# Attention transposes in step 3 with the projection a batch later, and one exponential over both banks of transposed scores for each pair of heads

## The chip, the cores and the metric

The kernel runs on one core of a Trainium2 chip. The metric is the device time of one execution in microseconds (us); less is better. The core's engines work side by side, each on its own list of instructions, and wait for one another through semaphores: TensorE (PE in the profile; PEld is its weight load), VectorE (DVE), ScalarE (ACT), GpSimd (POOL) and SyncE (SP), which starts most DMAs.

## The reference

One transformer block with a conditioned layer norm, in float32, for 16 batches of 256 tokens of 256 features, with 16 heads of 16 features and an MLP of 1024.

```python
h = _adaln(x, t_vec, Wss1, bss1)
qkv = _linear(h, Wqkv, bqkv).reshape(B, L, 3, nh, hd)
q = qkv[:, :, 0].transpose(0, 2, 1, 3)
k = qkv[:, :, 1].transpose(0, 2, 1, 3)
v = qkv[:, :, 2].transpose(0, 2, 1, 3)
scores = jnp.einsum('bhqd,bhkd->bhqk', q, k) / jnp.sqrt(jnp.asarray(hd, x.dtype))
scores = scores + attn_mask + attn_bias
scores = jnp.where(key_padding_mask[:, None, None, :], big_neg, scores)
w = jax.nn.softmax(scores, axis=-1)
attn_out = jnp.einsum('bhqk,bhkd->bhqd', w, v)
attn_out = attn_out.transpose(0, 2, 1, 3).reshape(B, L, H)
x = x + _linear(attn_out, Wproj, bproj)
h2 = _adaln(x, t_vec, Wss2, bss2)
m = _linear(jax.nn.gelu(_linear(h2, Wmlp1, bmlp1), approximate=False), Wmlp2, bmlp2)
return x + m
```

`_adaln` normalizes each token, scales it by 1 + s and adds a shift; s and shift come from the batch's condition vector.

## The kernel before

**Staging.** Attention runs first, over the 16 batches; the MLP follows, over the same 16 batches (`chunk` c). Each engine has its own function `batch(b, ...)`, written by hand, and a loop over the middle batches; what each engine does in which order is only what these functions say. A batch has eight steps `s`, one for each pair of heads. Inside a step an engine does the pair's part of attention, and the `if s == ...` lines put other work of this or a neighbouring batch there. The flags `prev`, `prev2`, `nxt`, `nxt2`, ... leave work out at both ends.

**A pair of heads.** In step s TensorE multiplies q and k (`scores`: four products; two heads, or *units*, of which each goes to one of three score banks in turn). VectorE adds the bias and takes the row's maximum (`bias_and_max`, once a unit, two instructions of the profile's L813) into the tile `shifted`; GpSimd subtracts the maximum (`shift_unit`). Three steps later TensorE transposes the pair (`transpose_scores`, 16 transposes, into the two banks `trans_ps[0]` and `trans_ps[1]`, 64 query rows of a tile in each), and ScalarE takes the exponential of both banks, one instruction a bank (`exp_unit`). In steps 0 and 4 TensorE multiplies the probabilities of eight heads with v (`attend`).

**After the softmax.** ScalarE copies the product out (`evacuate_attn`); in step 6 TensorE turns it (`transpose_o`, into the banks `attn_ps` and `job_x`), in step 7 VectorE divides by the sums (`normalize`). In the next batch's step 0 TensorE transposes that back (`transpose_attn`, four transposes into `job_x`); ScalarE rounds it (`round_attn`), VectorE takes the remainder (`split_attn`), TensorE multiplies by the projection (`project`, 12 products into `job_x`), and VectorE adds the input (`first_residual`). In the function of batch b these are the parts of batch b - 2.

**The next batches.** Steps 1 to 7 also hold the v, q and k products (12 each: `v_tiles` for b + 1, `q_tiles` and `k_tiles` for b + 2, in the bank `job_y`) and the transposes of the normalized input (`transpose_x`, step 3, same bank; it waits until v is evacuated).

**Two rules of order that the prediction uses.** TensorE's `scores` wait until the bank's last unit was read (semaphore `maxed`); by the rotation `SCORE_BANKS` step s needs the first unit of step s - 1, and step 0 the last unit of the batch before. And `transpose_scores` waits until both exponentials of the pair before are done (`exp_done`), since the two banks are not doubled.

**The ends.** In batch 0 `idle_products` fill steps 0, 2 and 6 of TensorE. After batch 15 TensorE still has three score transposes, two `attend`, the rest of the projection's work and the first MLP products; ScalarE has the three exponentials, then loads the table for GELU, and the MLP follows.

## Time and profile before

| | |
|---|---|
| median of 3 runs | 553.59 us (551.33 to 554.5) |
| the profiled execution | 550.69 us |
| its span, first to last instruction | 548.9 us |
| TensorE busy | 526.1 us (96% of the span) |
| VectorE / ScalarE / GpSimd busy | 421.7 / 316.1 / 340.5 us |
| chain that ended last | TensorE 90%, VectorE 3%, issue 3% |
| granted TensorE clock | 1.00 in every stretch |

"Busy" is the time in which at least one instruction of the engine ran; TensorE's instructions overlap, so its share is an upper bound of what it has to do. The chain that ended last is followed back from the last instruction to whatever released each instruction. Line numbers (L1046) are those of the kernel before.

### The profile page before, as it was taken

Reading aid. Unit: us, or ns where it says so; the run is one execution under the profiler, and the core shown is the slowest. Engines: PE = TensorE matmul, PEld = TensorE weight load, DVE = VectorE, ACT = ScalarE, POOL = GpSimd, SP = SyncE. Lnnn points to the kernel's source line nnn. Section 1 sums busy time; section 2 is a strip of 40 time slices with the busy share of each in tenths; the row PEclk is TensorE's granted clock in tenths of the full one; section 3 lists DMA queues with packets and bytes.
Section 4 is the critical chain, followed back from the end, with each engine's and each line's share of the span. In section 5 each row is a group of like instructions: output and inputs, shape, how many; then the busy total and the mean of one; then the engine's idle time right before and its main releaser. Section 6 shows DMA issues by size and latency. Waiting matters only on the chain.

```text
span 548.9 us, 19437 instructions
## 1 busy us (share of the span) xinstructions
PE 526.1 (96%) x6454; PEld 464.8 (85%) x6454; DVE 421.7 (77%) x1632; ACT 316.1 (58%) x666; POOL 340.5 (62%) x348
## 2 busy tenths in 40 slices
PE   3999999999999999999999999989999999999998
PEld 3988778778778778778788778779999999999997
DVE  3578889889899899898989997747656676656653
ACT  5446767767767767777877767692432223432240
POOL 4759998988988988989999988741121111121100
DMA  8574565465364355376474452000000100000101
GB/s 316 164 208 109 158 177 137 115 182 145 103 179 147 102 180 155 93 208 160 109 176 136 99 156 60 3 2 20 19 19 19 38 19 19 19 19 19 38 20 39
DMA packets 38893, 56.05 MB, mean 102 GB/s; under 512 B 4743, under 2 KB 31693, under 8 KB 38861
## 3 DMA queue, kind: packets, MB, share of 16 engines
q1 hardware_dynamic: 37360, 53.53, 34.2%
q10 hardware_dynamic: 1500, 2.13, 1.4%
q8 instruction: 16, 0.26, 0.2%
q14 instruction: 17, 0.13, 0.1%
HBM read 34.63 MB, written 20.99 MB: 101 GB/s over the span
## 4 chain that ended last, share of the span: by engine, by line
PE 90%; DVE 3%; issue 3%; ACT 1%; DMA 1%; ACTq 0%; DVEq 0%
PE trans_ps L1062 11%; PE scores_ps L1046 10%; PE attn_ps L1078 10%; PE job_y L993 6%; PE attn_ps L993 5%; PE attn_ps L994 5%; PE attn_ps L995 5%; PE job_y L994 4%; PE job_y L995 4%; PE scores_ps L993 4%; PE scores_ps L995 4%; PE scores_ps L994 4%; PE job_y L1002 3%; PE job_x L993 2%; DVE shifted L813 2%
## 5 line engine op out<-in xcount | busy, mean ns | idle before, releaser
L361 POOL TENSOR_TENSOR shifted<-shifted,row_max 128x512 f32<-128x512 f32 x256 | 260.5, 1044 | 37.0 <-DVE row_max L813 36.5
L813 DVE CUSTOM_DVE_ANT_0 shifted<-scores_ps,bias 128x256 f32<-128x256 f32 x512 | 186.3, 420 | 37.4 <-PE scores_ps L1046 33.9
L1062 PE MATMUL trans_ps<-ident,shifted 64*128 64x64 f32 x2048 | 86.7, 224 | 4.0 <-issue 2.2
L1062 PEld LDWEIGHTS trans_ps<-ident,shifted 64*128 64x128 f32 x2048 | 78.6, 139 | 9.8 <-issue 9.4
L356 POOL TENSOR_TENSOR ln_rs<-ln_ve,minus_half 128x2 f32<-128x2 f32 x32 | 22.4, 701 | 102.9 <-DVE ln_ve L700 102.8
L515 ACT ACTIVATE probs_t<-trans_ps 128x512 f32<-128x512 f32 x128 | 69.4, 597 | 27.2 <-PE trans_ps L1062 26.0
L515 ACT ACTIVATE more_probs<-trans_ps 128x512 f32<-128x512 f32 x128 | 69.6, 599 | 22.2 <-PE trans_ps L1062 22.0
L467 ACT ACTIVATE hT<-job_y,mod 128x256 f32<-128x256 f32 x32 | 16.3, 562 | 103.6 <-PE job_y L1002 103.5
L993 PE MATMUL attn_ps<-w_hi,gelu_hi 128*128 128x256 f32 x240 | 68.3, 284 | 0.0
L1046 PE MATMUL scores_ps<-stack 49*128 49x256 f32 x512 | 64.5, 327 | 3.6 <-DVE row_max L813 2.6
L994 PE MATMUL attn_ps<-w_lo,gelu_hi 128*128 128x256 f32 x240 | 67.0, 279 | 0.0
L995 PE MATMUL attn_ps<-w_hi,gelu_lo 128*128 128x256 f32 x240 | 66.9, 279 | 0.0
L1046 PEld LDWEIGHTS scores_ps<-stack 49*128 49x128 f32 x512 | 39.4, 184 | 26.4 <-issue 18.0
L993 PE MATMUL scores_ps<-hT_hi,w_hi 128*128 128x256 f32 x176 | 49.6, 282 | 0.0
L995 PE MATMUL scores_ps<-hT_hi,w_lo 128*128 128x256 f32 x176 | 49.5, 281 | 0.0
L994 PE MATMUL scores_ps<-hT_lo,w_hi 128*128 128x256 f32 x176 | 49.5, 281 | 0.0
L994 PEld LDWEIGHTS attn_ps<-w_lo,gelu_hi 128*128 128x128 f32 x240 | 45.1, 188 | 0.0
L993 PEld LDWEIGHTS attn_ps<-w_hi,gelu_hi 128*128 128x128 f32 x240 | 45.1, 188 | 0.0
L995 PEld LDWEIGHTS attn_ps<-w_hi,gelu_lo 128*128 128x128 f32 x240 | 45.1, 188 | 0.0
L883 DVE TENSOR_TENSOR gelu_lo<-shifted,gelu_hi 128x512 fp32r<-128x512 f32 x60 | 41.4, 692 | 4.4 <-ACT gelu_hi L589 2.5
L813 DVE DVE_READ_ACCUMULATOR2_ANT row_max<- 128x1 f32 x512 | 42.3, 83 | 0.0
L957 DVE TENSOR_TENSOR result<-attn_ps,tokens 128x512 f32<-128x512 f32 x15 | 10.4, 692 | 38.5 <-PE attn_ps L995 38.5
(181 smaller groups left out, 1276.1 us busy)
## 6 DMA issues: line engine op xcount, KB each, us to landing
stack<-qk_parts SPq DMA_DIRECT2D x186, 128.0 KB
qk_parts<-qk SPq DMA_DIRECT2D x30, 512.0 KB, 4.2
tokens<-in_x_dram SPq DMA_DIRECT2D x16, 256.0 KB, 3.1
out_dram<-result SPq DMA_DIRECT2D x15, 256.0 KB, 2.1
probs_t<-in_L_cond_Wmlp_dram SPq DMA_DIRECT2D x1, 1024.0 KB, 7.8
stack<-pad_scores SPq DMA_DIRECT2D x64, 4.0 KB
result<-in_L_cond_Wmlp_dram SPq DMA_DIRECT2D x4, 256.0 KB, 4.1
shifted<-in_L_cond_Wqkv_dram SPq DMA_DIRECT2D x1, 768.0 KB, 6.8
```

The costliest lines, as they stand in the source:

```text
L356: pool.tensor_tensor(ln_rs[:], ln_ve[:], minus_half[:], ALU.pow).then_inc(ln_rstd, 1)
L361: pool.tensor_tensor(s, s, row_max[:, u, :].unsqueeze(2).to_broadcast([P, 2, S]), ALU.subtract).then_inc(shift_done, 1)
L515: act.activation(probs_of_pair[p].rearrange("p j t (q r) -> p (j t q) r", r=P)[:, :, 64 * half:64 * half + 64], trans_ps[half][:].rearrang ...
L813: dve.tensor_tensor_reduce(out=shifted[:, u % 8, qt], in0=scores_ps[SCORE_BANKS[u]][:, qt], in1=bias[:, qt], scale=1.0, scalar=-FLT_MAX, o ...
L883: dve.tensor_tensor(g_lo[:, part], gelu[:, part], g_hi[:, part].bitcast(F32), ALU.subtract).then_inc(gelu_split, 1)
L993: pe.matmul(out, l_hi, r_hi, start=(n == 0 and not begun), stop=False)
L994: pe.matmul(out, l_hi, r_lo, start=False, stop=False)
L995: last = pe.matmul(out, l_lo, r_hi, start=False, stop=(n == len(terms) - 1))
L1002: last = pe.transpose(job_y[:, c, t * P:(t + 1) * P], xhat[:, t, c * P:(c + 1) * P], ident[:])
L1046: last = pe.matmul(scores_ps[SCORE_BANKS[2 * p + half]][:, qt], stack[rows, p // 4, 0, p % 4, qt * P:(qt + 1) * P], stack[rows, p // 4, 1, ...
L1062: last = pe.transpose(trans_ps[half][:, k, (2 * kt + qt) * 64:(2 * kt + qt + 1) * 64], shifted[rows, 2 * (p % 4) + k, qt, kt * P:(kt + 1) ...
L1078: last = pe.matmul(attn_ps[32 * k:32 * k + 32, g], v_ones[:, kt, h, :], probs_of_pair[h // 2][:, h % 2, kt], start=(kt == 0), stop=(kt == ...
```

## The change

It has two parts. First, work moves inside the batch, on three engines:

- TensorE: `transpose_attn(b - 2)` from step 0 to step 3, behind `transpose_x`; the projection to step 1 and a batch later (`project(b - 3)`); the v products from step 1 to step 2. `project` now also waits for the normalization of the batch after its own, `transpose_attn` for the residual of the batch before (both use `job_x`), and `transpose_o` for the split instead of the residual.
- VectorE: `split_attn(b - 2)` from step 1 to step 5; the residual from step 5 to step 2 and a batch later.
- ScalarE: `round_attn(b - 2)` from step 1 to step 4; `evacuate_v` from step 2 to step 3.

At the end one projection more is left over, so the seam between attention and MLP gets `project(B - 3)` and a new order. Batch 2 is written out ahead of the loops of TensorE and VectorE, which begin with batch 3.

Second, the two banks of transposed scores become one tile, `both_trans`, and one exponential (`exp_pair`, 1024 elements a partition) reads both.

```diff
@@ -149,3 +149,4 @@
         scores_ps = [bank("scores_ps0"), bank("scores_ps1"), bank("scores_ps2")]
-        trans_ps = [bank("trans_ps0"), bank("trans_ps1")]
+        both_trans = ctx.enter_context(nc.psum_tensor("trans_ps", [P, 2, 2, S], F32))
+        trans_ps = [both_trans[:, half] for half in range(2)]
         attn_ps = bank("attn_ps")
@@ -510,8 +511,7 @@
-            def exp_unit(b, p, half):
+            def exp_pair(b, p):
                 act.wait_ge(transposed, PAIRS * b + p + 1)
-                if half == 0:
-                    wait(act, attended, 2 * b - 1 + p // 4)
-                act.activation(probs_of_pair[p].rearrange("p j t (q r) -> p (j t q) r", r=P)[:, :, 64 * half:64 * half + 64],
-                               trans_ps[half][:].rearrange("p j (t r) -> p (j t) r", r=64), ACT.Exp).then_inc(exp_done, 1)
+                wait(act, attended, 2 * b - 1 + p // 4)
+                act.activation(probs_of_pair[p].rearrange("p j t (q w r) -> p w (j t q) r", w=2, r=64),
+                               both_trans[:].rearrange("p w j (t r) -> p w (j t) r", r=64), ACT.Exp).then_inc(exp_done, 2)
@@ -604,5 +604,3 @@
                         evacuate_attn(b - 1, 0)
-                    if s == 1 and prev2:
-                        round_attn(b - 2)
-                    if s == 2 and nxt:
+                    if s == 3 and nxt:
                         evacuate_v(b + 1, job_y, 1 - odd)
@@ -612,2 +610,4 @@
                         modulate(B + chunk, chunk, 1)
+                    if s == 4 and prev2:
+                        round_attn(b - 2)
                     if s == 5 and prev:
@@ -617,9 +617,8 @@
                         round_q(b + 2)
-                    if chunk is not None and (chunk, s) in ((0, 6), (1, 0), (1, 2), (1, 6)):
-                        save_up({(0, 6): 0, (1, 0): 1, (1, 2): 2, (1, 6): 3}[chunk, s])
-                    for half in range(2):
-                        if s >= 3:
-                            exp_unit(b, s - 3, half)
-                        elif prev:
-                            exp_unit(b - 1, s + 5, half)
+                    if chunk is not None and (chunk, s) in ((0, 6), (1, 0), (1, 3), (1, 6)):
+                        save_up({(0, 6): 0, (1, 0): 1, (1, 3): 2, (1, 6): 3}[chunk, s])
+                    if s >= 3:
+                        exp_pair(b, s - 3)
+                    elif prev:
+                        exp_pair(b - 1, s + 5)
                     if s == 7 and nxt3:
@@ -646,9 +645,7 @@
-            for half in range(2):
-                exp_unit(B - 1, 5, half)
+            exp_pair(B - 1, 5)
             evacuate_attn(B - 1, 0)
+            exp_pair(B - 1, 6)
             round_attn(B - 2)
-            for p in (6, 7):
-                for half in range(2):
-                    exp_unit(B - 1, p, half)
+            exp_pair(B - 1, 7)
             gelu_part(0, 0)
...
@@ -906,4 +903,4 @@
                         ln_stats_of(B + chunk_next, chunk_next)
-                    if s == 1 and prev2:
-                        split_attn(b - 2)
+                    if s == 2 and prev3:
+                        first_residual(b - 3)
                     if s == 2 and nxt3:
@@ -925,3 +922,3 @@
                     if s == 5 and prev2:
-                        first_residual(b - 2)
+                        split_attn(b - 2)
                     if s == 7 and prev:
@@ -930,5 +927,6 @@
-            batch(0, prev=False, prev2=False)
-            batch(1, prev2=False)
-            with dve.Fori(2, B - 3) as b:
+            batch(0, prev=False, prev2=False, prev3=False)
+            batch(1, prev2=False, prev3=False)
+            batch(2, prev3=False)
+            with dve.Fori(3, B - 3) as b:
                 batch(b)
@@ -939,7 +937,8 @@
+            first_residual(B - 3)
             ln_moments_of(B + 2, 2)
-            split_attn(B - 2)
-            first_residual(B - 2)
             ln_normalize(B + 2, 2)
+            split_attn(B - 2)
             split_gelu(0, 0, gelu_hi, gelu_lo)
+            first_residual(B - 2)
             split_gelu(0, 1, gelu_hi, gelu_lo)
@@ -1082,6 +1081,9 @@
-            def transpose_o(b):
+            def transpose_o(b, last=False):
                 pe.wait_ge(attn_evacuated, 2 * b + 2)
-                wait(pe, x1_ready, b)
+                if last:
+                    pe.wait_ge(x1_ready, b)
+                else:
+                    wait(pe, n_split, b)
                 pe.nop(nofuse=True)
...
@@ -1097,2 +1099,4 @@
                 pe.wait_ge(normalized, 2 * b + 2)
+                wait(pe, x1_ready, b)
+                pe.nop(nofuse=True)
                 for t in range(TT):
@@ -1103,4 +1107,6 @@
-            def project(b):
+            def project(b, behind_o=True):
                 pe.wait_ge(n_split, b + 1)
+                if behind_o:
+                    pe.wait_ge(normalized, 2 * (b + 1) + 2)
                 for t in range(TT):
...
@@ -1202,10 +1208,8 @@
                         attend(b - 1, 0)
-                    if s == 0 and prev2:
-                        transpose_attn(b - 2)
                     if s in (0, 2, 6) and not prev:
                         idle_products(10)
-                    if s == 1 and nxt:
+                    if s == 1 and prev3:
+                        project(b - 3)
+                    if s == 2 and nxt:
                         v_tiles(b + 1, job_y)
-                    if s == 2 and prev2:
-                        project(b - 2)
                     if s == 4 and not prev:
@@ -1222,4 +1226,6 @@
                         transpose_x(B + 1)
-                    if chunk is not None and (chunk, s) in ((0, 5), (0, 7), (1, 1), (1, 5)):
-                        first_up_part({(0, 5): 0, (0, 7): 1, (1, 1): 2, (1, 5): 3}[chunk, s])
+                    if s == 3 and prev2:
+                        transpose_attn(b - 2)
+                    if chunk is not None and (chunk, s) in ((0, 5), (0, 7), (1, 2), (1, 5)):
+                        first_up_part({(0, 5): 0, (0, 7): 1, (1, 2): 2, (1, 5): 3}[chunk, s])
                     if s == 7 and chunk == 1:
...
@@ -1252,3 +1259,3 @@
             attend(B - 1, 0)
-            transpose_attn(B - 2)
+            project(B - 3)
             transpose_scores(B - 1, 6)
@@ -1256,7 +1263,8 @@
             up_part(1, up_ps[1])
+            transpose_attn(B - 2)
             transpose_scores(B - 1, 7)
-            project(B - 2)
             attend(B - 1, 1)
+            project(B - 2, behind_o=False)
             up_part(2, up_ps[2])
-            transpose_o(B - 1)
+            transpose_o(B - 1, last=True)
             pe.wait_ge(exp_done, UNITS * B)
```

Left out are the new flag `prev3` in the signatures and first calls, and `behind_o=False` at the call of the last projection.

The first place is TensorE's steps 0 to 4 in batch 14, which is written out and has the same order as the loop: `trans_ps` rows are score transposes, `attn_ps<-...v_ones` the `attend`, `job_x<-ident,attn` the transposes of attention, `job_y<-wqkv_hi,hT_hi` the first of 12 v products, `job_x<-wproj_hi,attnT_hi` the first of 12 of the projection, `job_y<-ident,xhat` those of x. Before:

```order
L1078 MATMUL attn_ps<-probs_t,v_ones 32x256 [waits normalized,v_installed,exp_done]
L1101 MATMUL job_x<-ident,attn 128x128 [waits normalized]
L1046 MATMUL scores_ps<-stack 128x256 [waits maxed]
L1062 MATMUL trans_ps<-ident,shifted 128x64 [waits shift_done,exp_done]
L993 MATMUL job_y<-wqkv_hi,hT_hi 128x256 [waits k_split]
...
L1046 MATMUL scores_ps<-stack 128x256 [waits maxed]
...
L993 MATMUL job_x<-wproj_hi,attnT_hi 128x256 [waits n_split]
...
L1046 MATMUL scores_ps<-stack 128x256 [waits maxed]
...
L1002 MATMUL job_y<-ident,xhat 128x128 [waits xhat_ready,v_evacuated]
L1046 MATMUL scores_ps<-stack 128x256 [waits stack_loaded1,maxed]
```

Now:

```order
L1077 MATMUL attn_ps<-probs_t,v_ones 32x256 [waits normalized,v_installed,exp_done]
L1045 MATMUL scores_ps<-stack 128x256 [waits maxed]
L1061 MATMUL trans_ps<-ident,shifted 128x64 [waits shift_done,exp_done]
L992 MATMUL job_x<-wproj_hi,attnT_hi 128x256 [waits normalized,n_split]
...
L1045 MATMUL scores_ps<-stack 128x256 [waits maxed]
...
L992 MATMUL job_y<-wqkv_hi,hT_hi 128x256 [waits k_split]
...
L1045 MATMUL scores_ps<-stack 128x256 [waits maxed]
...
L1001 MATMUL job_y<-ident,xhat 128x128 [waits xhat_ready,v_evacuated]
L1105 MATMUL job_x<-ident,attn 128x128 [waits normalized,x1_ready]
L1045 MATMUL scores_ps<-stack 128x256 [waits stack_loaded1,maxed]
```

The transposes of attention stand in step 3 behind those of x, the projection stands in step 1 with one more wait, v in step 2.

The second place is TensorE's steps 1 to 3 of batch 0, where `job_x<-wqkv_hi` are the idle products. Before:

```order
L1046 MATMUL scores_ps<-stack 128x256 [waits maxed]
L993 MATMUL job_y<-wqkv_hi,hT_hi 128x256 [waits q_split]
...
L1046 MATMUL scores_ps<-stack 128x256 [waits maxed]
L1185 MATMUL job_x<-wqkv_hi 128x256 x10
L1046 MATMUL scores_ps<-stack 128x256 [waits maxed]
L1062 MATMUL trans_ps<-ident,shifted 128x64 [waits shift_done]
L1002 MATMUL job_y<-ident,xhat 128x128 [waits xhat_ready,v_evacuated]
```

Now:

```order
L1045 MATMUL scores_ps<-stack 128x256 [waits maxed]
L1045 MATMUL scores_ps<-stack 128x256 [waits maxed]
L1191 MATMUL job_x<-wqkv_hi 128x256 x10
L992 MATMUL job_y<-wqkv_hi,hT_hi 128x256 [waits q_split]
...
L1045 MATMUL scores_ps<-stack 128x256 [waits maxed]
L1061 MATMUL trans_ps<-ident,shifted 128x64 [waits shift_done]
L1001 MATMUL job_y<-ident,xhat 128x128 [waits xhat_ready,v_evacuated]
```

Step 1 holds only its scores, and step 2 the idle products and the v products.

The third place is TensorE at the seam, from the first score transposes behind batch 15's last scores on; `scores_ps<-hT_hi,w_hi` are MLP products. Before:

```order
L1062 MATMUL trans_ps<-ident,shifted 128x64 [waits shift_done,exp_done]
L1078 MATMUL attn_ps<-probs_t,v_ones 32x256 [waits normalized,v_installed,exp_done]
L1101 MATMUL job_x<-ident,attn 128x128 [waits normalized]
L1062 MATMUL trans_ps<-ident,shifted 128x64 [waits shift_done,exp_done]
L993 MATMUL scores_ps<-hT_hi,w_hi 128x256 [waits maxed]
...
L1062 MATMUL trans_ps<-ident,shifted 128x64 [waits shift_done,exp_done]
L993 MATMUL job_x<-wproj_hi,attnT_hi 128x256 [waits n_split]
...
L1078 MATMUL attn_ps<-more_probs,v_ones 32x256 [waits attn_evacuated,exp_done]
```

Now:

```order
L1061 MATMUL trans_ps<-ident,shifted 128x64 [waits shift_done,exp_done]
L1077 MATMUL attn_ps<-probs_t,v_ones 32x256 [waits normalized,v_installed,exp_done]
L992 MATMUL job_x<-wproj_hi,attnT_hi 128x256 [waits normalized,n_split]
...
L1061 MATMUL trans_ps<-ident,shifted 128x64 [waits shift_done,exp_done]
L992 MATMUL scores_ps<-hT_hi,w_hi 128x256 [waits maxed]
...
L1105 MATMUL job_x<-ident,attn 128x128 [waits normalized,x1_ready]
L1061 MATMUL trans_ps<-ident,shifted 128x64 [waits shift_done,exp_done]
L1077 MATMUL attn_ps<-more_probs,v_ones 32x256 [waits attn_evacuated,exp_done]
L992 MATMUL job_x<-wproj_hi,attnT_hi 128x256 [waits n_split]
```

The projection of batch 13 is new there, ahead of the second score transposes; the transposes of attention of batch 14 stand ahead of the third, and batch 14's projection behind the second `attend`.

## Rows read from the trace of the kernel before

**Rows 1.** Windows of the looped batches and the MLP: busy time of each engine.

```profile
88.45:312.11 223.66, 218.99 (x3257) 178.20 (x3256) 201.47 (x914) 163.64 (x335) 202.66 (x202) 1.00 0.53 144
369.81:548.90 179.09, 176.50 (x1507) 176.29 (x1505) 112.62 (x259) 57.98 (x147) 25.91 (x26) 1.00 0.07 24
```

**Rows 2.** Timeline, TensorE, batch 6: start, duration, operation, idle before.

```profile
149.53 0.50 PE L1046 MATMUL scores_ps<-stack 49*128 49x256 f32 x4
...
152.42 0.66 PE L1101 MATMUL job_x<-ident,attn 128*128 128x128 f32 x4
153.00 0.50 PE L1046 MATMUL scores_ps<-stack 49*128 49x256 f32 x4
...
158.07 0.51 PE L1046 MATMUL scores_ps<-stack 49*128 49x256 f32 x4
...
159.01 0.66 PE L1002 MATMUL job_y<-ident,xhat 128*128 128x128 f32 x4
159.68 0.50 PE L1046 MATMUL scores_ps<-stack 49*128 49x256 f32 x4
160.39 0.71 PE L1062 MATMUL trans_ps<-ident,shifted 64*128 64x64 f32 x16 [0.21 <-issue]
...
162.90 0.50 PE L1046 MATMUL scores_ps<-stack 49*128 49x256 f32 x4
...
165.44 0.51 PE L1046 MATMUL scores_ps<-stack 49*128 49x256 f32 x4
...
167.10 0.50 PE L1046 MATMUL scores_ps<-stack 49*128 49x256 f32 x4 [0.16 <-DVE row_max L813]
167.67 0.71 PE L1062 MATMUL trans_ps<-ident,shifted 64*128 64x64 f32 x16
...
169.95 0.50 PE L1046 MATMUL scores_ps<-stack 49*128 49x256 f32 x4
```

**Rows 3.** Timeline, ScalarE, batch 6, the exponentials of step 3.

```profile
159.20 1.09 ACT L515 ACTIVATE probs_t<-trans_ps 128x512 f32<-128x512 f32 x2 [1.55 <-PE trans_ps L1062]
```

**Rows 4.** Timeline, VectorE, batch 6.

```profile
155.13 0.88 DVE L833 SCALAR_TENSOR_TENSOR attnT_lo<-job_x,qkv_bias,attnT_hi 128x256 fp32r<-128x256 f32 x2
...
157.92 0.26 DVE L700 TENSOR_SCALAR ln_ve<-ln_mv 128x2 f32<-128x2 f32 x1
158.75 0.42 DVE L813 CUSTOM_DVE_ANT_0 shifted<-scores_ps,bias 128x256 f32<-128x256 f32 x1 [0.57 <-PE scores_ps L1046]
...
162.55 0.77 DVE L714 SCALAR_TENSOR_TENSOR ln_nm<-ln_mv,ln_rs 128x2 f32<-128x2 f32 x1
...
165.01 0.69 DVE L842 TENSOR_TENSOR tokens<-job_x,tokens 128x512 f32 x1
166.18 0.42 DVE L813 CUSTOM_DVE_ANT_0 shifted<-scores_ps,bias 128x256 f32<-128x256 f32 x1 [0.47 <-PE scores_ps L1046]
...
169.03 0.42 DVE L813 CUSTOM_DVE_ANT_0 shifted<-scores_ps,bias 128x256 f32<-128x256 f32 x1
```

**Rows 5.** Timeline, GpSimd, batch 6, two subtractions.

```profile
157.12 2.04 POOL L361 TENSOR_TENSOR shifted<-shifted,row_max 128x512 f32<-128x512 f32 x2 [0.47 <-DVE row_max L813]
```

**Rows 6.** Groups by line and shape, ScalarE: busy, mean ns of one, idle.

```profile
L515 ACT ACTIVATE more_probs<-trans_ps 128x512 f32<-128x512 f32 x128 | 69.6, 599 | 22.2 <-PE trans_ps L1062 22.0
...
L533 ACT ACTIVATE w_hi<-result 128x512 fp32r<-128x512 f32 x4 | 2.5, 634 | 0.0
...
L533 ACT ACTIVATE w_hi<-probs_t 128x1024 fp32r<-128x1024 f32 x2 | 2.0, 1048 | 0.0
```

**Rows 7.** Timeline of all engines, batch 0, ahead of step 2.

```profile
34.38 0.41 DVE L813 CUSTOM_DVE_ANT_0 shifted<-scores_ps,bias 128x256 f32<-128x256 f32 x1
...
35.30 0.50 PE L1046 MATMUL scores_ps<-stack 49*128 49x256 f32 x4
```

**Rows 8.** Timeline of ScalarE and TensorE at the seam.

```profile
361.17 1.28 ACT L582 ACT_TABLE_LOAD   x1
...
369.40 0.66 PE L1002 MATMUL job_y<-ident,xhat 128*128 128x128 f32 x4 [0.84 <-ACT shifted L582]
```

More of the change, by code:

```diff
@@ L889, in split_h2, with batch @@
                 split_modulated(c)
-            def batch(b, prev=True, prev2=True, nxt=True, nxt2=True, nxt3=True, chunk=None, chunk_next=None):
+            def batch(b, prev=True, prev2=True, prev3=True, nxt=True, nxt2=True, nxt3=True, chunk=None, chunk_next=None):
                 for s in range(PAIRS):
@@ L937, in _ @@
             batch(B - 1, nxt=False, nxt2=False, nxt3=False, chunk=1)
+            first_residual(B - 3)
             ln_moments_of(B + 2, 2)
+            ln_normalize(B + 2, 2)
             split_attn(B - 2)
+            split_gelu(0, 0, gelu_hi, gelu_lo)
             first_residual(B - 2)
-            ln_normalize(B + 2, 2)
-            split_gelu(0, 0, gelu_hi, gelu_lo)
             split_gelu(0, 1, gelu_hi, gelu_lo)
@@ L1091, in transpose_o @@
                             rows = slice(64 * half, 64 * half + 64)
-                            last = pe.transpose((attn_ps, job_x)[half][:, qt, 64 * g:64 * g + 64],
+                            done = pe.transpose((attn_ps, job_x)[half][:, qt, 64 * g:64 * g + 64],
                                                 attn_t[rows, g, qt * P:(qt + 1) * P], ident[rows, rows])
-                last.then_inc(o_transposed, 2)
+                done.then_inc(o_transposed, 2)
             def transpose_attn(b):
                 pe.wait_ge(normalized, 2 * b + 2)
+                wait(pe, x1_ready, b)
+                pe.nop(nofuse=True)
                 for t in range(TT):
@@ L1192, in mlp_up_part, with batch @@
                 up_part(j, up_ps[j])
-            def batch(b, prev=True, prev2=True, nxt=True, nxt2=True, chunk=None):
+            def batch(b, prev=True, prev2=True, prev3=True, nxt=True, nxt2=True, chunk=None):
                 for s in range(PAIRS):
@@ L1239, in _ @@
             idle_products(16)
-            batch(0, prev=False, prev2=False)
+            batch(0, prev=False, prev2=False, prev3=False)
             pe.wait_ge(mod_ready, 4)
@@ L1243, in _ @@
             pe.wait_ge(w_split, 10)
-            batch(1, prev2=False)
-            with pe.Fori(2, B - 2) as b:
+            batch(1, prev2=False, prev3=False)
+            batch(2, prev3=False)
+            with pe.Fori(3, B - 2) as b:
                 batch(b)
@@ L1289, in _ @@
             mlp_down(0)
-            project(B - 1)
+            project(B - 1, behind_o=False)
             with pe.Fori(2, B - 1) as c:
```

## Prediction

> **What bounds the kernel now.** I read three views in this order: the busy time by stretches, then the timeline of one batch engine by engine, then the same for the start and for the seam between attention and MLP. In the eleven looped batches, 3 to 13, TensorE is busy 218.99 of 223.66 us and no other engine comes near it [rows 1]; that is 20.33 us a batch, and the stretch after 369.81 is almost all TensorE too. So only what shortens TensorE's own line of work, or a wait inside it, can count. The waits are small and sit at known places. In batch 6 (149.53 to 169.95) I write S0 to S7 for the starts of the four score products of steps 0 to 7, and put all times against S0.
>
> - Steps 0 and 4 have the same kind of work (scores, score transposes, one `attend`), but step 0 takes 2.89 up to its transposes of attention (149.53 to 152.42) and step 4 takes 3.22 (159.68 to 162.90) [rows 2]. The difference is the wait of step 4's score transposes, 160.39: they may write only when the exponentials of step 3 have read the banks, and those end at 159.20 + 1.09 = 160.29 [rows 3].
> - S4, S7 and the next S0 wait for VectorE. Scores of a step need the bank of the first unit of the step before. The scores start .93, .92 and .92 after the start of the unit that they need: 158.75 to 159.68, 166.18 to 167.10, 169.03 to 169.95 [rows 2, 4]. So from S6 (165.44) to the next S0, 4.51 us, the chain is VectorE's: unit 12 can start only .74 after S6, then come unit 12, the q split, units 13 and 14, and unit 15 at 169.03.
> - Step 7's score transposes (167.67, .57 after their scores) also start late, behind an exponential [rows 2]. But TensorE's work after them ends just when S0 is released by VectorE, so this wait costs nothing of its own.
>
> **The change part by part.**
>
> *Transposes of attention from step 0 to step 3.* They cost 153.00 - 152.42 = .58 wherever they stand. Step 0 (S0 to S1) falls from 3.47 to 2.89. Step 3 now holds scores and score transposes (.94, 158.07 to 159.01), the transposes of x (the same shape, .58) and these (.58): 2.10 instead of 1.61 [rows 2]. It is long enough to hide both of its waits: VectorE's unit 6 (S4 could go at 1.61) and the exponentials (160.29 is 2.22 after S3, and step 4's transposes now come behind scores that start at 2.10). Step 4 then falls from 3.22 to 2.89. Sum: -.58 + .49 - .33 = -.42 a batch.
>
> *Projection to step 1, V products to step 2.* Both are 12 products, (158.07 - 153.00)/2 = 2.53 for either step [rows 2], so the exchange costs nothing in the loop. The projection's new wait, for both halves of the normalization, is over when it is asked: VectorE normalizes ahead of the batch's unit 0, and S1 has waited for that unit. V is evacuated a step later: by ScalarE in about .6, the time of another 128x512 operation of it [rows 6], from S3 on, and the transposes of x need it .94 after S3. That is tight, not late.
>
> *VectorE.* Split (.88) and residual (.69) change places: the residual goes to step 2, the split from step 1 to step 5 [rows 4]. In step 5 the idle .47 ahead of unit 12 (166.18) covers the extra .19. But step 4 no longer waits, so VectorE's work of step 4 ends nearer to S5; adding it up operation by operation I get unit 12 free to start .2 to .3 before the scores of S6 let it. The price if that cover goes is every us that it is late, as the chain from S6 to S0 has no slack. What is queued behind the split on VectorE is unit 12, and TensorE's `transpose_o` now waits for the split too, with .2 to spare. In step 2 the residual pushes the small variance operation (157.92) back by .6. It took .26 and ended as GpSimd's first of two subtractions did (157.12 + 1.02); a like one, at 162.55, took .77 under GpSimd's work [rows 4, 5]. Later by .6, it would stand under the second subtraction. I take .65 for it instead of .26; unit 6 then starts about .4 later and S4 is held by VectorE again, by .05. So -.37 a batch instead of -.42.
>
> The Trainium skill (SBUF — State Buffer, section "SBUF: two separate sides") says that VectorE and GpSimd share one pair of SBUF ports as an exclusive lock, held for a whole instruction while the other fully blocks. The .77 of the row at 162.55, for two columns, agrees. By that rule the operation waits to the end of the second subtraction, which gives the -.37 and -4.1 us over eleven batches; by the .26 of its row unchanged it would be -.42 and -4.6.
>
> *One exponential for two.* The pair takes 1.09 [rows 3], one alone .60 [rows 6]. No row has one of 128x1024 from two banks. The nearest: a copy of 128x1024 takes 1.048 and one of 128x512 .634, so 512 more elements cost .41 [rows 6]; which on .60 gives 1.01, .08 less than the pair. Bounds: .95 below, were the second 512 elements to take only .35; above, 1.2, as if the second bank were two instructions that do not overlap (2 x .60). I take 1.01. ScalarE has room (163.64 of 223.66 [rows 1]), the step 4 wait is hidden already, and step 7's is not the one that ends last, so it is worth nothing in the loop.
>
> *The loop, then:* 11 x -.37 = -4.1 us. Bounds -.45 and 0 a batch.
>
> *Batches 1 and 2.* The first projection now comes in batch 3, so batch 2 loses 1.60 of products, but S2 there is held by VectorE's unit 2; it keeps about .7, and the loop's gain on top. Batch 1 moves V into a step that waited anyway. Together -1.2 (estimate, -.6 to -1.6).
>
> *Batch 0.* Here the V products move out of step 1, and nothing comes into it. S2 (35.30) does not come sooner, since VectorE's unit 2 starts at 34.38 and the .92 follow [rows 7]. Step 2 gets V's 1.60 beside its idle products. Some .2 to .4 of it is eaten by waits that stood at the fourth score products. +1.4 (1.0 to 1.6).
>
> *Batches 14, 15.* In 14 VectorE's rounding of the MLP's input already sets S6, and the longer split comes behind it: +.2. 15 gains .3. Together -.1.
>
> *The seam.* One more projection (1.60) stands ahead of the last score transposes, and the transposes of attention (.58) move ahead of them as well, while those of the old place are gone. So the last exponential starts 1.60 later, and a bit more as ScalarE rounds attention just before it. From its end the chain is ScalarE's: the table load at 361.17, the GELUs, and TensorE released by a GELU at 369.40 [rows 8]. All of it moves by +1.8 (1.5 to 2.2), and behind it TensorE has no idle time (176.50 of 179.09) to take it up [rows 1].
>
> *Sum:* -4.1 - 1.2 + 1.4 - .1 + 1.8 = **-2.2 us**, on the profiled execution's own 550.69 (548.9 span and 1.8 around it): 548.5, or -.40%. On the median of the runs, 553.59, that is **551.4**.
>
> **The rivals.**
>
> *The gain in full, the ends for little.* If the V products of batch 0 and the added projection of the seam fall into waits of TensorE (its idle .84 ahead of 369.40 speaks for it [rows 8], ScalarE as its releaser against it), the ends cost about 1 instead of 3.2 and the loop gives -4.6: -4.9 us, -.9%, 548.7 on the median.
>
> *It doesn't do what it says.* The waits removed at S4 are taken by the next one. VectorE is busy 201.47 of 223.66, GpSimd 202.66 [rows 1]; if unit 10 or the second bank's exponential then holds S5 or step 5's transposes, the loop gains only .1 a batch. -1.1 + 1.9 = +.8 us, +.1%, 554.4. Against it: each of these has at least .2 in my times.
>
> *Slower: the split in step 5.* If ScalarE's rounding, or shifts blocked longer under GpSimd, bring the split's end later than S6 + .74, `transpose_o` and unit 12 are late together, and S0 with them by as much. From .37 a batch on the loop gains nothing, from .45 on the kernel is .5% slower; at .6, 11 x .23 + 1.9 = +4.4 us, +.8%, 558.0. For it: no slack from S6 to S0. Against: by my times the rounding ends 1.7 after S4, and the split comes 5 after.
>
> **How the numbers follow.** A measurement of this kernel can tell about .5% from no change; 551.33 to 554.5 are runs of one kernel. Chances: forecast .55, gain in full .17, not doing what it says .15, slower .13. The forecast's own range is 549.9 to 552.9 (-.67 to -.13%); .17 of its .55 lie beyond -.5%. So faster .34, same .38 + .15 = .53, slower .13. The range takes in the second and third case, 548.3 to 555.0, and leaves out the slower one and a little of the first rival.
>
> **What would show it.** In the profile after: looped batches of 19.9 to 20.0; S3 to S4 2.1 to 2.2, S0 to S1 and S4 to S5 2.9 with no idle at step 4's transposes; S6 to S0 still 4.5, with S0 .92 behind unit 15. Batch 0 and the seam longer by 1.4 and 1.8. The variance operation at .6 to .7. An exponential of 1.0. It is wrong if the loop's batch is not under 20.2, if the seam is not longer, or if a wait shows ahead of `transpose_o`.

## The result and the profile after

The changed kernel takes 550.49 us (median of 20 runs, 548.86 to 553.76), the kernel before 552.75 (20 runs beside them): ratio 0.9959, 95% interval 0.9945 to 0.9973. Predicted were 551.4 on a median of 553.59, a ratio of 0.9960.

The profiled execution of after took 551.74 us, its span is 549.9. That is longer than the 548.9 of before, because TensorE's granted clock fell ahead of batch 0 and in it here (rows below) and the execution of before happened to be at 1.00 throughout. Timed executions of both kernels mostly have a mean granted clock between 0.991 and 0.997; stretch by stretch, only those at the same clock are compared.

First the windows of after that answer to [rows 1], with batch 0 ahead of them; the last three columns are granted clock, DMA share and GB/s.

```profile
33.20:54.06 20.86, 19.14 (x195) 17.14 (x194) 15.99 (x76) 7.71 (x12) 16.04 (x17) 0.89 0.38 118
92.85:311.25 218.40, 215.24 (x3256) 178.22 (x3257) 205.32 (x913) 157.60 (x246) 201.77 (x202) 1.00 0.54 148
370.77:549.90 179.13, 176.47 (x1504) 176.27 (x1504) 112.62 (x259) 58.06 (x148) 25.99 (x26) 1.00 0.07 24
```

The eleven looped batches, 3 to 13, fell from 223.66 to 218.40 us, the MLP is unchanged. TensorE's idle time in the loop went from 4.67 to 3.16, its busy time from 218.99 to 215.24: where nothing waits, a matmul starts before the one ahead of it has ended (below, transposes .31 behind the start of scores that last .50), so the duration of the first covers part of a wait of the second, and idle time alone undercounts the gain.

| stretch | before | after | change | predicted |
|---|---|---|---|---|
| batch 0 | 17.71 | 20.86 at clock 0.89; 19.04 at 1.00 (run e2) | +1.33 | +1.4 |
| batches 1, 2 | 39.58 | 38.79 | -0.79 | -1.2 |
| loop, 11 batches | 223.66 | 218.40 | -5.26 | -4.1 |
| batch 14 | 20.68 | 20.57 | -0.11 | +0.2 |
| batch 15, to its first `attend` | 21.81 | 21.25 | -0.56 | -0.3 |
| seam, to the MLP's first down product | 15.21 | 17.70 | +2.49 | +1.8 |
| rest | 179.09 | 179.13 | +0.04 | 0 |

The sum is -2.86, where -2.2 was predicted; the medians differ by 2.26. The loosest term is that of batches 1 and 2: in the nine other profiles with the changed order (runs below) they take 38.62 to 39.73, and in five of those the first scores of batch 3 wait .28 to 1.03 for a DMA that loads what they read. Run e7 has the longest such wait; the kernel before and e1 have none.

```profile
91.42 0.50 PE L1045 MATMUL scores_ps<-stack 49*128 49x256 f32 x4 [1.03 <-DMA stack<-qk_parts]
```

The 2.0 us by which batch 0 starts later (33.20 against 31.16) go with the clock and not with the change: in the runs below, whose instructions ahead of it are the same, it starts at 30.83 to 31.19 where the granted clock ahead of it was 1.00, and at 32.68 to 33.26 where it was 0.92 to 0.97.

Now batch 6 of after, TensorE, to be held against [rows 2]: the scores start at 152.37 (S0), 155.21, 157.72, 160.25 (S3), 162.32 (S4), 165.11, 167.65, 169.31 (S7), 172.16.

```profile
152.37 0.50 PE L1045 MATMUL scores_ps<-stack 49*128 49x256 f32 x4
...
155.21 0.50 PE L1045 MATMUL scores_ps<-stack 49*128 49x256 f32 x4
...
160.25 0.50 PE L1045 MATMUL scores_ps<-stack 49*128 49x256 f32 x4
160.59 0.66 PE L1061 MATMUL trans_ps<-ident,shifted 64*128 64x64 f32 x16
161.18 0.66 PE L1001 MATMUL job_y<-ident,xhat 128*128 128x128 f32 x4
161.67 0.60 PE L1105 MATMUL job_x<-ident,attn 128*128 128x128 f32 x4
162.32 0.50 PE L1045 MATMUL scores_ps<-stack 49*128 49x256 f32 x4
162.63 0.69 PE L1061 MATMUL trans_ps<-ident,shifted 64*128 64x64 f32 x16
...
165.11 0.50 PE L1045 MATMUL scores_ps<-stack 49*128 49x256 f32 x4
...
167.65 0.51 PE L1045 MATMUL scores_ps<-stack 49*128 49x256 f32 x4
...
169.31 0.50 PE L1045 MATMUL scores_ps<-stack 49*128 49x256 f32 x4 [0.16 <-DVE row_max L810]
...
172.16 0.50 PE L1045 MATMUL scores_ps<-stack 49*128 49x256 f32 x4
```

Step 4's transposes now start .31 behind their scores with no wait (162.63), where they started .71 behind them. VectorE and GpSimd in the same batch, beside [rows 4, 5]:

```profile
157.43 4.04 POOL L362 TENSOR_TENSOR shifted<-shifted,row_max 128x512 f32<-128x512 f32 x4 [0.69 <-DVE row_max L810]
```

```profile
159.84 0.69 DVE L839 TENSOR_TENSOR tokens<-job_x,tokens 128x512 f32 x1
...
160.72 0.78 DVE L697 TENSOR_SCALAR ln_ve<-ln_mv 128x2 f32<-128x2 f32 x1
161.41 0.41 DVE L810 CUSTOM_DVE_ANT_0 shifted<-scores_ps,bias 128x256 f32<-128x256 f32 x1
...
167.28 0.87 DVE L830 SCALAR_TENSOR_TENSOR attnT_lo<-job_x,qkv_bias,attnT_hi 128x256 fp32r<-128x256 f32 x2
168.39 0.42 DVE L810 CUSTOM_DVE_ANT_0 shifted<-scores_ps,bias 128x256 f32<-128x256 f32 x1 [0.25 <-PE scores_ps L1045]
```

The variance operation ends at 161.50 with GpSimd's subtractions (157.43 + 4.04), unit 6 starts at 161.41 and S4 .91 behind it. Ahead of unit 12 .25 of idle time is left. Last the seam, beside [rows 8]: ScalarE, GpSimd, VectorE, TensorE.

```profile
361.20 1.28 ACT L582 ACT_TABLE_LOAD   x1
```

```profile
362.24 3.84 POOL L395 TENSOR_TENSOR tokens<-tokens,b_row 128x512 f32<-128x512 f32 x3
```

```profile
365.34 1.29 DVE L880 TENSOR_TENSOR gelu_lo<-shifted,gelu_hi 128x512 fp32r<-128x512 f32 x1 [2.12 <-ACT gelu_hi L589]
366.56 0.68 DVE L839 TENSOR_TENSOR tokens<-job_x,tokens 128x512 f32<-128x512 f32 x1
```

```profile
367.34 0.24 PE L1094 MATMUL attn_ps<-ident,attn_t 64*128 64x64 f32 x1 [0.97 <-issue]
...
369.57 0.63 PE L1105 MATMUL job_x<-ident,attn 128*128 128x128 f32 x4
370.03 0.60 PE L1001 MATMUL job_y<-ident,xhat 128*128 128x128 f32 x4
```

The transposes of x, which were released by a GELU, now come behind the transposes of attention, and these, through `transpose_o` and the normalization, behind VectorE's residual at 366.56. The split ahead of that residual takes 1.29, where the next one takes .68 (at 367.16): GpSimd's additions of bias rows last until 366.08. The table load comes 8.13 after the last batch's first `attend` (353.07) instead of 6.57.

### The profile page after: what moved, and what is told of

It reads as the page before. It is cut to its first block, busy times and chain, and to the rows that moved or that the text cites. A ratio compares the mean times of both kernels' runs of the same rounds, so it can differ in the third digit from the quotient of the medians.

```text
span 549.9 us, 19277 instructions
## 1 busy us (share of the span) xinstructions
PE 525.0 (95%) x6454; PEld 468.3 (85%) x6454; DVE 429.8 (78%) x1632; ACT 307.5 (56%) x538; POOL 340.0 (62%) x348
## 4 chain that ended last, share of the span: by engine, by line
PE 86%; DVE 5%; issue 4%; DMA 2%; POOL 1%; ACTq 0%; ACT 0%; DVEq 0%; POOLq 0%
PE trans_ps L1061 10%; PE scores_ps L1045 10%; PE attn_ps L1077 9%; PE job_y L992 5%; PE attn_ps L992 5%; PE attn_ps L993 5%; PE attn_ps L994 5%; PE scores_ps L992 4%; PE job_y L993 4%; PE scores_ps L994 4%; PE job_y L994 4%; PE scores_ps L993 4%; PE job_y L1001 3%; DVE shifted L810 2%; PE job_x L992 2%
## 5 line engine op out<-in xcount | busy, mean ns | idle before, releaser
L515 ACT ACTIVATE more_probs<-trans_ps 128x1024 f32<-128x1024 f32 x64 | 65.8, 1028 | 45.2 <-PE trans_ps L1061 45.0
L515 ACT ACTIVATE probs_t<-trans_ps 128x1024 f32<-128x1024 f32 x64 | 65.9, 1030 | 9.6 <-PE trans_ps L1061 9.2
```

The source lines that it names most:

```text
L515: act.activation(probs_of_pair[p].rearrange("p j t (q w r) -> p w (j t q) r", w=2, r=64), both_trans[:].rearrange("p w j (t r) -> p w (j t ...
```

## The experiments

Each was timed beside the kernel before, whose median was 553.4 us for the first four, 552.19 for the next three and 553.53 for the last three. "Seam" is the time from the last batch's first `attend` to the MLP's first down product, "loop" batches 3 to 13. Terms of about 1 us are read from these stretches: the intervals of e3, e4 and e5 all overlap that of the changed kernel, and e10, which joins the three, is clear of it.

**e1: only the merged exponential.** The kernel before with this alone:

```diff
-                    for half in range(2):
-                        if s >= 3:
-                            exp_unit(b, s - 3, half)
+                    if s >= 3:
+                        exp_pair(b, s - 3)
```

> The kernel before with one exponential over both banks in place of two, and nothing moved. If the exponential is worth little (the prediction): one of 128x1024 takes 1.03 us instead of 1.09 for the pair, step 4's score transposes in the loop wait .06 less, so S4 to S5 goes from 3.22 to 3.16 and the loop from 223.66 to about 223.0; the time is -0.7 us, between 0 and -1 (ratio 0.998 to 1.000). If the exponential carries the gain of the whole change: the loop comes to 220 or less, ratio 0.996 or below.

553.22 us, ratio 1.0006 [0.9986, 1.0025]; loop 223.54, S4 to S5 3.21. It is worth nothing, and not even the .06 came. TensorE and ScalarE of e1 in batch 6, steps 3 and 4:

```profile
159.58 0.66 PE L1059 MATMUL trans_ps<-ident,shifted 64*128 64x64 f32 x16
...
161.55 0.71 PE L1059 MATMUL trans_ps<-ident,shifted 64*128 64x64 f32 x16 [0.21 <-issue]
```

```profile
160.42 1.02 ACT L515 ACTIVATE probs_t<-trans_ps 128x1024 f32<-128x1024 f32 x1 [1.59 <-PE trans_ps L1059]
```

It ends 1.86 after the transposes start. Before, the pair of [rows 3] ended 1.87 after its transposes:

```profile
158.42 0.66 PE L1062 MATMUL trans_ps<-ident,shifted 64*128 64x64 f32 x16
```

The single exponential is shorter, but begins .84 behind the transposes' start instead of .78. In step 5 it begins as before (.81) and ends .06 sooner, and the step is no shorter for it (2.54).

**e2: only the move.** The changed kernel with two exponentials again:

```diff
-                act.activation(probs_of_pair[p].rearrange("p j t (q w r) -> p w (j t q) r", w=2, r=64),
-                               both_trans[:].rearrange("p w j (t r) -> p w (j t) r", r=64), ACT.Exp).then_inc(exp_done, 2)
+                for half in range(2):
+                    act.activation(probs_of_pair[p].rearrange("p j t (q r) -> p (j t q) r", r=P)[:, :, 64 * half:64 * half + 64],
+                                   trans_ps[half].rearrange("p j (t r) -> p (j t) r", r=64), ACT.Exp).then_inc(exp_done, 1)
```

> The changed kernel with the exponential split into two again, everything moved as it is. If the gain is the move's (the prediction): step 4's transposes come behind exponentials that have ended, S0 to S1 stays at 2.84 and S4 to S5 at 2.80, looped batches 19.8 to 19.95, and the time is that of the changed kernel or up to 0.7 us more (ratio to the kernel before 0.995 to 0.998). If the exponential carries the gain: looped batches return to 20.2 and more, ratio 0.999 to 1.001.

550.16 us, ratio 0.9964 [0.9943, 0.9985]; loop 218.54, seam 17.71. The move is the whole gain. Here the clock was 1.00 in all of batch 0, and the batch took 1.33 more than before:

```profile
32.74:51.78 19.04, 17.12 (x196) 15.26 (x196) 16.05 (x76) 8.02 (x17) 16.05 (x17) 1.00 0.35 111
```

TensorE's busy time is that of before (17.11), its idle time went from .60 to 1.92.

**e3: one VectorE operation in the seam.**

```diff
-            split_gelu(0, 0, gelu_hi, gelu_lo)
             first_residual(B - 2)
+            split_gelu(0, 0, gelu_hi, gelu_lo)
```

> The changed kernel with one operation moved in the seam: VectorE adds the residual of batch 14 ahead of the first split of a GELU instead of behind it. If the seam is held by VectorE (read from the profile after: the transposes of the last batch's attention wait for that residual, 366.56 + .68, which stands behind the split of 365.34): the first product of the MLP comes 17.0 us after the last batch's first attend instead of 17.70, and the kernel gains 0.6 us (0.3 to 0.9) on the changed one. If it is held by ScalarE's chain, as the prediction said: the seam stays at 17.7 and the time does not change.

549.69 us, ratio 0.9954 [0.9932, 0.9977]; seam 16.77, .93 less. TensorE in the seam of e3:

```profile
368.72 0.66 PE L1001 MATMUL job_y<-ident,xhat 128*128 128x128 f32 x4 [0.17 <-ACT shifted L582]
```

With the residual out of the way ScalarE's GELU releases the transposes of x again, as before. So the +2.49 are two terms: 1.56 of ScalarE's chain (16.77 against 15.21) and .93 of VectorE's order.

**e4: V of batch 0 in step 1.**

```diff
-                    if s == 2 and nxt:
+                    if s == (2 if prev else 1) and nxt:
                         v_tiles(b + 1, job_y)
```

(and the evacuation for batch 0 in step 2 again).

> The changed kernel with the V products left in step 1, and evacuated a step earlier, for batch 0 alone, where no projection takes their place. If moving V out of step 1 is what lengthened batch 0 (the prediction: +1.4): batch 0, from its first scores to those of batch 1, is 17.7 us again, as before, and the kernel gains 1.4 us on the changed one. If the fall of the granted clock in batch 0 (0.89 from 33.2 to 54.1) comes from TensorE's idle time in step 1 (1.5 us ahead of its scores), the clock stays at 1.00 there too and the gain is 2 to 3.5. If the clock falls for another reason, it falls here as well, in the profile or in about as many of the executions, and the gain is 1.4 or less.

549.36 us, ratio 0.9941 [0.9917, 0.9965]. The profiled batch 0:

```profile
32.70:52.15 19.45, 19.06 (x196) 17.07 (x196) 16.10 (x76) 7.71 (x12) 16.00 (x17) 0.88 0.43 129
```

TensorE's idle time is .39 again, and the batch is 1.41 shorter than that of the changed kernel (20.86) at nearly the same clock; what remains over 17.7 is the clock, at 0.88. The clock fell here too, so TensorE's idle time in step 1 is not needed for a fall. The 1.3 to 1.4 us rest on these two batches and on the idle times of e2 and e4.

**e5: the variance operation ahead of the residual.**

```diff
-                    if s == 2 and prev3:
-                        first_residual(b - 3)
                     if s == 2 and nxt3:
                         ln_aggregate(b + 3)
...
+                    if s == 2 and prev3:
+                        first_residual(b - 3)
```

> The changed kernel with VectorE's aggregation and variance operation of step 2 ahead of the residual instead of behind it. If the variance operation is held until GpSimd's running subtraction ends (in the profile after it ends at 161.50 and 260.67, GpSimd's subtractions at 161.47 and 260.65): ahead of the residual it ends with the subtraction before that, VectorE's next unit starts .2 to .3 earlier, S3 to S4 falls from 2.07 to what TensorE's own work takes, about 2.0, and in batches 11 to 13 from 2.24 to the same; the loop gains 1.0 us (0.5 to 1.3). If the two engines do not hold each other up: the variance operation stays at .77 wherever it stands, and nothing changes. If VectorE gets in only when GpSimd's whole row of subtractions is through: the residual and the next unit come .6 later, and the loop loses 5 us and more.

549.97 us, ratio 0.9955 [0.993, 0.9979]; loop 217.39, 1.01 less, S3 to S4 1.95, batch 14 .32 less. GpSimd and VectorE in batch 6:

```profile
157.25 4.04 POOL L362 TENSOR_TENSOR shifted<-shifted,row_max 128x512 f32<-128x512 f32 x4 [0.69 <-DVE row_max L810]
```

```profile
159.95 0.37 DVE L697 TENSOR_SCALAR ln_ve<-ln_mv 128x2 f32<-128x2 f32 x1
160.25 0.69 DVE L839 TENSOR_TENSOR tokens<-job_x,tokens 128x512 f32 x1
```

The variance operation ends at 160.32, with the third of the four subtractions (157.25 + 3 x 1.01 = 160.28). It waits for one subtraction and not for the row of them. In the changed kernel it ends within .04 of the end of a subtraction in each of batches 4 to 13. Of the 1.01, .70 come from batches 11 to 13. In the eight batches before, .31 in all, most of what S3 to S4 gains is lost again from S4 to S5 (2.86 for 2.79 in batch 6): the exponential of step 3 now ends at 162.28, just ahead of step 4's transposes at 162.38.

**e6: the split done twice.**

```diff
                 dve.wait_ge(n_rounded, 2 * b + 2)
                 dve.nop(nofuse=True)
+                for t in range(CT if twice else 0):
+                    dve.scalar_tensor_tensor(spare_lo[:, t], job_x[:, t], qkv_bias[:, 4 + t, bass.ds(b, 1)],
+                                             attnT_hi[:, t].bitcast(F32), ALU.add, ALU.subtract)
```

> The changed kernel with the split of attention done twice in step 5, the first time into a tile that nobody reads: .79 us more on VectorE between units 11 and 12. If the chain from S6 to S0 has no slack but the idle time ahead of unit 12 (.25 in the profile after; the prediction said .2 to .3, and every us beyond it is lost): S6 to S7 goes from 1.66 to 2.2, the looped batch from 19.86 to 20.4, and the kernel is 13 batches x .54 = 7 us slower than the changed one (5 to 8), 0.9% slower than the kernel before. If later work takes the delay up: 2 us or less.

557.35 us, ratio 1.0079 [1.0051, 1.0106]; S6 to S7 2.10 instead of 1.66 in batches 4 to 9, loop 223.07, which is .42 a batch. TensorE and VectorE in batch 6:

```profile
167.00 0.51 PE L1049 MATMUL scores_ps<-stack 49*128 49x256 f32 x4
169.10 0.51 PE L1049 MATMUL scores_ps<-stack 49*128 49x256 f32 x4
```

```profile
166.62 0.86 DVE L831 SCALAR_TENSOR_TENSOR spare_lo<-job_x,qkv_bias,attnT_hi 128x256 fp32r<-128x256 f32 x2
167.41 0.86 DVE L834 SCALAR_TENSOR_TENSOR attnT_lo<-job_x,qkv_bias,attnT_hi 128x256 fp32r<-128x256 f32 x2
168.19 0.41 DVE L811 CUSTOM_DVE_ANT_0 shifted<-scores_ps,bias 128x256 f32<-128x256 f32 x1
```

Unit 12 starts 1.19 after S6 instead of .74, and S7 .91 behind it. Of the added .79 some .35 were covered; the rest was lost, and in batches 4 to 9 nothing later took it up. Batch 14 lost 2.26: .79, all of the added work, from S6 to S7, and 1.47 behind S7, where the granted clock was 0.50 from 334 to 336.

**e7: another order of the seam.**

```diff
             attend(B - 1, 0)
-            project(B - 3)
             transpose_scores(B - 1, 6)
+            project(B - 3)
+            transpose_scores(B - 1, 7)
+            transpose_attn(B - 2)
             pe.wait_ge(maxed, 2 * UNITS * B)
             up_part(1, up_ps[1])
-            transpose_attn(B - 2)
-            transpose_scores(B - 1, 7)
```

(with ScalarE's and VectorE's orders to match, and e3's).

> The changed kernel with the seam in another order: the last two score transposes directly behind the first attend and the projection of batch 13, the transposes of batch 14's attention behind them; ScalarE rounds that attention after the last exponential; VectorE splits it ahead of the MLP's normalization and adds batch 14's residual ahead of the first split of a GELU. If two chains hold the seam, VectorE's (one residual moved gave .93) and ScalarE's from the last exponential on: both come about 2 us earlier, the first product of the MLP comes 15.4 to 15.9 us after the last batch's first attend instead of 17.70, and the kernel gains 2 us on the changed one. If the TensorE products between them are what lasts: 16.7 as with the residual alone, and a gain of .9.

551.93 us, ratio 0.9986 [0.996, 1.0012]; seam 17.32. A miss: VectorE's splits of the GELU took 3.36 us for two, while GpSimd added bias rows.

```profile
362.98 3.36 DVE L880 TENSOR_TENSOR gelu_lo<-shifted,gelu_hi 128x512 fp32r<-128x512 f32 x2
```

```profile
361.46 4.32 POOL L395 TENSOR_TENSOR tokens<-tokens,b_row 128x512 f32<-128x512 f32 x3
```

The profile (mean clock 0.997) is .38 better than after in the seam, the median is not: half of e7's executions had a mean clock of 0.988 to 0.991. In which stretch it fell there no trace shows. The five at 0.997 have a median of 549.54, beside 549.28 of the changed kernel's ten.

**e9: e7 with GpSimd's additions earlier.**

```diff
-            rstd(B + 2)
             add_b_proj(B - 2)
             add_b_proj(B - 1)
-            for c in range(3):
+            for c in range(2):
                 add_b_2(c)
+            rstd(B + 2)
+            add_b_2(2)
```

> The seam in the new order of the run before, and GpSimd's additions of bias rows (two of the projection's, two of the MLP's) ahead of its inverse root, in the time from 352.6 to 358.3 in which it was idle. If those additions hold VectorE (there the two splits of a GELU took 3.36 us and ended at 366.3 behind GpSimd's 365.8, where two without it take 1.28): the splits take 1.3, the last transposes of attention come 2 us earlier, and the first product of the MLP 15.3 us (15.1 to 15.9) after the last batch's first attend instead of 17.32; 2.4 us less than the changed kernel. If GpSimd has no part in it: 17.3 again.

546.79 us, ratio 0.9888 [0.9861, 0.9915]; seam 15.43, 2.27 less than in the changed kernel. The ratio shows more than that, as every execution of e9 had a mean clock of 0.996 or 0.997; those at 0.997 have a median of 546.73, 2.55 under the changed kernel's 549.28. VectorE's two splits, with nothing on GpSimd beside them:

```profile
362.07 1.28 DVE L881 TENSOR_TENSOR gelu_lo<-shifted,gelu_hi 128x512 fp32r<-128x512 f32 x2
```

**e10: e3, e4 and e5 together.**

> The changed kernel with V left in step 1 of batch 0, the variance operation ahead of the residual, and batch 14's residual ahead of the first split of a GELU; the seam's order otherwise as in the changed kernel. If the three terms add up (1.4, 1.3 and .9): 3.6 us less than the changed kernel, ratio 0.988 to 0.992. If not: 0.994 and above.

546.6 us, ratio 0.9885 [0.9855, 0.9914]; loop 217.38, seam 16.77. The terms add up: against after, at the same clock of 0.89 in batch 0, that batch is 1.41 shorter, the loop 1.02, batch 14 .29 and the seam .93, 3.65 in all for the 3.6 expected.

**e8: e4, e5 and e9 together.**

> The changed kernel with V left in step 1 of batch 0, the variance operation ahead of the residual, the seam's new order, and GpSimd's bias additions of the seam ahead of its inverse root. If the terms are separate and add up (start 1.4, loop and batch 14 1.3, seam 2.4): looped batches of 19.76, a seam of 15.3, and 5 us less than the changed kernel, ratio 0.986 to 0.989 to the kernel before. If only TensorE's idle time moves about: less than half of it, 0.993 and above.

545.27 us, ratio 0.9865 [0.9834, 0.9895]; loop 217.31, seam 15.42. It beats both kernels.

## Why the prediction was right, and where not

The time came out as forecast, -0.41% for -0.40%, as a sum whose two largest terms, the loop and the seam, were off. Step by step:

- *Transposes to step 3: right, mis-sized.* In most batches S0 to S1 fell by .59 (.58 predicted), S3 to S4 grew by .46 (.49 and .05 of lock), S4 to S5 fell by .43 where .33 was taken. The .33 took step 0 of batch 6 for the measure of step 4 without its wait: that step 0 was longer (3.47) than most (3.43), and step 4 without its wait takes 2.79, not 2.89. That makes -.55 in batches 4 to 10 instead of -.37. In batches 11 to 13 GpSimd runs later, the variance operation takes longer (.93 to 1.02), S3 to S4 is 2.24 and the gain .31. On average -.48 a batch, just beyond the bound of -.45.
- *The lock on the variance operation: right* in place and mechanism, mis-sized: it took .78 where .65 was taken. Without the lock S3 to S4 is 1.95 (e5), so in batch 6 it costs .12 there and not .05, and TensorE's own work in that step was over-estimated by .15 (2.10). Over the loop its price is 1.0 us (e5). The Trainium skill (SBUF — State Buffer, "SBUF: two separate sides") says that a VectorE operation with two SBUF inputs (against a GpSimd operation that reads SBUF), or in a 2-port mode, blocks GpSimd's or is blocked by it for a whole instruction, whichever starts first. The runs agree: 3.36 against 1.28 for two splits with two SBUF inputs, and for the residual, one of whose inputs is in PSUM, .69 under GpSimd's subtractions (batch 6 of e5) and .69 with GpSimd idle (at 361.46 in e9).
- *One exponential: 1.03 us where 1.01 was taken,* and worth nothing, as predicted; e1 shows that where it had been in the way, in step 3, it ended no sooner.
- *The chain from S6 to S0: right.* 4.51 in both profiles; cover at unit 12 .25 by the row and about .35 by e6, where .2 to .3 was predicted. What exceeds it is lost in full, as the rival of the late split had it, but its condition was not met, and its threshold was too low: from .37 a batch on nothing was to be left of the loop's gain, and e6, with .42 lost, still has .59 of it (223.07 against 223.66).
- *Batch 0: right,* +1.33 for +1.4.
- *Batches 1, 2, 14 and 15: small, and off in part.* Batches 1 and 2 gained .79 for 1.2; by the other profiles it is anything from .96 to a loss of .15, as the wait for the DMA ahead of batch 3, which the prediction did not have, comes and goes. Batch 14 came out at -.11 for +.2: S5 to S7, which wait for VectorE there, cost .47, and the other steps gave .58.
- *The seam: wrong in part.* ScalarE's chain costs 1.56, for the 1.8 predicted. The other .93 was not in the prediction: that all would move "by +1.8" with ScalarE's chain overlooked that the change also puts the residual of batch 14 behind the first split of a GELU on VectorE, which GpSimd's bias additions stretch to 1.29, and that the last `transpose_o` waits for that residual.

The loop's extra gain (-1.2) and the seam's extra loss (+.7) are of opposite signs; part of the agreement is luck. Of the rivals, "doesn't do what it says" and "slower" are excluded by the loop; "the gain in full, the ends for little" had the loop's half right (-4.6 for -5.3) and the ends wrong (+3.8 for about +1).

## What to carry to other kernels

A wait inside a loop that is hidden by moving work under it pays once per turn; what the same move costs at the ends is paid once, but there every engine's own order must be read for what now stands in front of what. Take a step's duration from several turns of the loop, not from one. A shorter instruction helps only if its end, not its duration, comes earlier.

## What the runs showed of the hardware

VectorE and GpSimd hold each other up far from the loop as well: GpSimd's additions of bias rows cost 1.9 us of the end of e7 (seam 17.32), and nothing once they were moved ahead (15.43 in e9). Between two subtractions of GpSimd that follow each other VectorE gets in (e5: 160.32, the third of four having ended at 160.28). One ScalarE instruction over 1024 elements took .07 less than two over 512 in step 3 (1.02 against 1.09), but started .06 later; in most steps it started .04 to .06 later, in step 5 not. And the granted clock falls to its 1.2 GHz level for some us, in 11 of the 12 profiles here, mostly around the start (in e6 also in batch 14) and at places that differ from run to run. What sets off a fall these rows do not tell. In after's profile TensorE had been busy only .48 of the 2 us ahead of one:

```profile
36.00:38.00 2.00, 0.48 (x6) 0.33 (x4) 2.00 (x11) 0.00 (x0) 2.00 (x3) 0.97 0.98 339
38.00:40.00 2.00, 2.00 (x11) 1.86 (x9) 1.83 (x13) 0.00 (x0) 2.00 (x3) 0.50 0.03 8
```

In e4's it had been busy all the 2 us ahead of another:

```profile
42.00:44.00 2.00, 2.00 (x28) 1.98 (x30) 2.00 (x9) 1.02 (x1) 2.00 (x4) 1.00 0.47 135
44.00:46.00 2.00, 2.00 (x18) 1.93 (x15) 2.00 (x8) 1.02 (x1) 2.00 (x3) 0.54 0.83 195
```

And in e2 the third scores of batch 0 (36.86) had waited 1.52 for VectorE, exactly as in after (37.62), and the clock stayed at 1.00.
